# Splitting the second layer's token mixtures into nine and seven tiles in place of eight and eight

**Trace summary.** How to read it: one execution, slowest core, us unless ns; L and a number is a source line. 1 busy time by engine, 2 the same in 40 slices (tenths; PEclk the granted TensorE clock), 3 DMA queues, 4 the chain that set the end, 5 groups by cost and what they waited for, 6 DMA issues and landing times. The chain is left out here.

```text
span 2149.4 us, 36258 instructions
## 1 busy us (share of the span) xinstructions
PE 1770.1 (82%) x10514; PEld 834.1 (39%) x10516; DVE 1424.7 (66%) x2478; ACT 1111.6 (52%) x2246; POOL 382.2 (18%) x439
## 2 busy tenths in 40 slices
PE   3977899999999859648974499999999999847990
PEld 2962133333332349526962022222222222134990
DVE  5446766666663154454667989999999999254664
ACT  1533155555556525312531078888888888822450
POOL 1224000000000012326464200000000000005555
PEclk9987599999999969769987599999999999978995
DMA  5115500111100011133752111011011010001662
GB/s 189 33 33 180 137 17 16 29 30 30 30 15 1 23 30 35 35 131 105 202 166 71 19 29 25 18 26 27 18 25 27 18 25 18 1 1 40 186 192 72
DMA packets 119004, 123.75 MB, mean 58 GB/s; under 512 B 16321, under 2 KB 103617, under 8 KB 118162
## 3 DMA queue, kind: packets, MB, share of 16 engines
q1 hardware_dynamic: 105874, 92.41, 15.2%
q0 software_dynamic: 13056, 30.43, 5.1%
HBM read 76.45 MB, written 46.33 MB: 57 GB/s over the span
## 5 line engine op out<-in xcount | busy, mean ns | idle before, releaser
L511 ACT ACTIVATE a2s_probs<-a2s_ps_s 128x512 f32<-128x512 f32 x1024 | 534.8, 602 | 169.1 <-PE a2s_ps_s L421 168.0
L544 DVE TENSOR_REDUCE a2s_half_max<-a2s_ps_m 128x1 f32<-128x1024 f32 x512 | 596.6, 1217 | 33.6 <-PE a2s_ps_m L397 29.3
L511 ACT ACTIVATE a1s_probs<-a1s_ps_s 128x512 f32<-128x512 f32 x512 | 273.8, 600 | 259.6 <-PE a1s_ps_s L421 258.9
L544 DVE TENSOR_REDUCE a1s_half_max<-a1s_ps_m 128x1 f32<-128x1024 f32 x256 | 301.2, 1218 | 138.7 <-PE a1s_ps_m L397 138.7
L421 PE MATMUL a2s_ps_s<-a2s_sq,a2s_sk 64*128 64x512 f16 x1024 | 297.9, 386 | 19.9 <-ACT a2s_probs L511 18.2
L435 PE MATMUL a2s_ps_o<-a2s_probs,a2s_vh 128*32 128x512 f32 x2048 | 274.5, 608 | 0.8 <-ACT a2s_probs L511 0.7
L397 PE MATMUL a2s_ps_m<-a2s_mk,a2s_mq 64*128 64x512 f16 x1024 | 211.2, 401 | 57.1 <-DVE a2s_half_max L544 35.1
L435 PE MATMUL a1s_ps_o<-a1s_probs,a1s_vh 128*64 128x512 f32 x1024 | 248.8, 607 | 1.0 <-ACT a1s_probs L511 0.7
L421 PEld LDWEIGHTS a2s_ps_s<-a2s_sq,a2s_sk 64*128 64x128 f16 x1024 | 74.8, 93 | 321.3 <-ACT a2s_probs L511 290.7
L397 PE MATMUL a1s_ps_m<-a1s_mk,a1s_mq 96*128 96x512 f16 x512 | 171.6, 420 | 16.2 <-DMA a1s_mk<-parts_k 8.0
L421 PE MATMUL a1s_ps_s<-a1s_sq,a1s_sk 98*128 98x512 f16 x512 | 174.8, 386 | 9.0 <-ACT a1s_probs L511 9.0
(11 more groups left out here) (474 smaller groups left out, 2308.6 us busy)
## 6 DMA issues: line engine op xcount, KB each, us to landing
x_by_slot<-a1s_blank POOLq DMA_DIRECT2D x16, 512.0 KB, 12.5
m3g_x_in<-x_by_slot SPq DMA_DIRECT2D x32, 256.0 KB
y_by_expert<-m3e_y SPq DMA_DIRECT2D x32, 256.0 KB, 2.5
m4g_x_in<-x_by_slot SPq DMA_DIRECT2D x32, 256.0 KB, 3.1
y_by_expert<-m4e_y SPq DMA_DIRECT2D x32, 256.0 KB, 2.5
all_experts<-in_L_experts SPq DMA_DIRECT2D x1, 6144.0 KB, 17.5
all_experts<-in_L_w SPq DMA_DIRECT2D x1, 4104.0 KB
a2s_mq<-parts_q SPq DMA_DIRECT2D x128, 32.0 KB
```

What stands on the lines that cost most here:

```text
L511: act.activation(probs[:, q % SLOTS, :], ps_s[:, q % SBANKS, :], ACT.Exp, scale=scale).then_inc(exp_done, 1)
L544: dve.reduce_max(half_max[:, of, c // 2, c % 2:c % 2 + 1], ps_m[:, slot, :], AX.X).then_inc(m_used, 1)
```

**Starting point.**

- median of 3 runs: 2155.72 us (2152.4 to 2156.7)
- profiled execution, its own time: 2151.15 us
- its span: 2149.4 us
- busy: TensorE, VectorE, ScalarE, GpSimd: 82%, 66%, 52%, 18%
- granted TensorE clock, mean: 0.907
- m3: stores of expert groups, x32, first and last issued: 1010.6 and 1105.3 us
- m4: the same: 2004.0 and 2098.8 us
- store of a group, issue to landing (median): 2.5 us
- m3 and m4: first group brought in: 998.25 and 1991.95 us
- m4: last scatter of part 0 starts; VectorE's last shared-expert operation: 1985.66; 1990.78 us, 0.69 us long
- m4: last held gather starts; next phase's first and last gather start: 2093.24; 2103.58 and 2142.66 us
- the last gather of m4, start to landing, in the chain of waits: 2.53 us
- 16 zero fills of the x_by_slot tensors, 512 KB each, in the first attention: 203.0 to 236.3 us; GpSimd's next work there waits until 317.37 us

**Reference program.**

```python
def _L1_ffn_ref(x, router_w, router_bias, gate_w, up_w, down_w, sgate_w, sup_w, sdown_w):
    TOPK = 4
    flat = x.reshape(B * T, D)
    logits = flat.astype(jnp.float32) @ router_w.T + router_bias
    scores = jax.nn.softmax(logits, axis=-1)
    topk_scores, topk_idx = jax.lax.top_k(scores, TOPK)
    topk_scores = topk_scores / jnp.clip(topk_scores.sum(axis=-1, keepdims=True), 1e-12, None)
    h = jax.nn.silu(jnp.einsum('nd,ehd->neh', flat, gate_w)) * jnp.einsum('nd,ehd->neh', flat, up_w)
    expert_out = jnp.einsum('neh,edh->ned', h, down_w)
    sel = jnp.take_along_axis(expert_out, topk_idx[:, :, None], axis=1)
    out = (sel * topk_scores.astype(flat.dtype)[:, :, None]).sum(axis=1)
    out = out + jax.nn.silu(flat @ sgate_w.T) * (flat @ sup_w.T) @ sdown_w.T
    return out.reshape(B, T, D)

x = x + 0.5 * _L1_ffn_ref(_layernorm(x, axis=-1), ...)     # m3
x = x + _L1_attn_ref(_layernorm(x, axis=-1), ...)          # a2
x = x + 0.5 * _L1_ffn_ref(_layernorm(x, axis=-1), ...)     # m4
```

**Change tried.** Part 0 takes nine token tiles and part 1 seven. Counting the padding of each expert to full row tiles, part 0 has 68 row tiles (17 groups) and part 1 has 60 (15 groups); before, each had 64 (16 groups). The total stays 128 row tiles and 32 groups. Scatters go from 32 and 32 to 36 and 28, and so do the gathers of held rows and of the rest. The held gathers wait for 17 stored groups. The zero fill of the scatter targets goes from 16 DMAs of eight row tiles to 32 of four. One VectorE operation of the routing becomes two.

```diff
-BLANK = 8
+BLANK = 4
...
-        self.HELD = N // P // ms.PARTS * ms.K if ms.PARTS > 1 else 0
+        self.HELD = ms.part_ends[0] * ms.K if ms.PARTS > 1 else 0
...
-    return pool.indirect_dma_start(c.got[:, n, :], None, c.y_dram[n * c.parts // (NT * c.K)],
+    return pool.indirect_dma_start(c.got[:, n, :], None, c.y_dram[0 if n < c.HELD else -1],
                                    bass.IndirectOffsetOnAxis(ap=c.place[:, k, t:t + 1], axis=0))
...
-        self.PARTS = 2 if top > 1 else 1
-        most = (N * top // self.PARTS + experts * (P - 1)) // P
-        self.PART_TILES = -(-most // 4) * 4
-        self.TILES = self.PART_TILES * self.PARTS
+        self.part_ends = (9, NT) if top > 1 else (NT,)
+        self.PARTS = len(self.part_ends)
+        self.part_tokens = [slice(a, b) for a, b in zip((0,) + self.part_ends, self.part_ends)]
+        self.part_tiles = []
+        for tokens in self.part_tokens:
+            most = ((tokens.stop - tokens.start) * P * top + experts * (P - 1)) // P
+            self.part_tiles.append(-(-most // 4) * 4)
+        self.TILES = sum(self.part_tiles)
...
-            then(dve.tensor_scalar(count_i[:, :].rearrange("p (h e) -> p e h", h=PARTS),
-                                   upto[:, :, :].rearrange("p e (h t) -> p e h t", h=PARTS)[:, :, :, PT - 1],
-                                   float(P - 1), None, ALU.add))
+            for part, end in enumerate(ms.part_ends):
+                last = dve.tensor_scalar(count_i[:, part * E:(part + 1) * E], upto[:, :, end - 1], float(P - 1), None, ALU.add)
+            then(last)
...
     def scatter(self, pool, part):
-        for t in range(part * NT // self.ms.PARTS, (part + 1) * NT // self.ms.PARTS):
+        for t in range(NT)[self.ms.part_tokens[part]]:
             for k in range(self.ms.K):
                 pool.indirect_dma_start(self.x_slots[part], bass.IndirectOffsetOnAxis(ap=self.place[:, k, t:t + 1], axis=0),
                                         self.xn[:, t, :], None).then_inc(self.scattered[part], 16)
 
     def bring(self, sp, g, t_done):
-        part, first = g * 4 // self.ms.PART_TILES, g * 4 % self.ms.PART_TILES == 0
-        if first:
-            sp.wait_ge(self.scattered[part], 16 * self.ms.K * NT // self.ms.PARTS)
+        part = self.ms.part_of(4 * g)
+        tokens = self.ms.part_tokens[part]
+        if 4 * g == self.ms.first_tile(part):
+            sp.wait_ge(self.scattered[part], 16 * self.ms.K * (tokens.stop - tokens.start))
...
                 slots.scatter(pool, part)
 
             for par in range(2):
-                pool.wait_ge(stored[par], 16 * (ms.PART_TILES // 8))
+                pool.wait_ge(stored[par], 16 * ((ms.part_tiles[0] // 4 + 1 - par) // 2))
             for n in range(combine.HELD):
                 gather_row(pool, combine, n, n // ms.K, n % ms.K).then_inc(held, 16)
             pool.wait_ge(held, 16 * combine.HELD)
...
```

More of the change, by code:

```diff
@@ L651, in __init__ @@
         self.K, self.place, self.weight, self.y_dram, self.x_sb, self.got = ms.K, place, weight, y_dram, x_sb, got
-        self.parts = ms.PARTS
-        self.HELD = N // P // ms.PARTS * ms.K if ms.PARTS > 1 else 0
+        self.HELD = ms.part_ends[0] * ms.K if ms.PARTS > 1 else 0
         self.row_in = [sc.sem(f"row_in{t}") for t in range(NT)]
@@ L1091, in __init__, with part_of, first_tile @@
         self.name, self.E, self.K, self.F = name, experts, top, hidden
-        self.PARTS = 2 if top > 1 else 1
-        most = (N * top // self.PARTS + experts * (P - 1)) // P
-        self.PART_TILES = -(-most // 4) * 4
-        self.TILES = self.PART_TILES * self.PARTS
+        self.part_ends = (9, NT) if top > 1 else (NT,)
[6 more added lines that the diff above has]
+        self.TILES = sum(self.part_tiles)
+    def part_of(self, tile):
+        return next(i for i in range(self.PARTS) if tile < sum(self.part_tiles[:i + 1]))
+    def first_tile(self, part):
+        return sum(self.part_tiles[:part])
 def routing_phase(nc, prefix, ms, logits, softmax, place, lane, tile, weight, expert_row, ident, before, ones_bf,
@@ L1116, in routing_phase @@
         inv = sc.sb("inv", [P, NT])
-        PARTS, PT = ms.PARTS, NT // ms.PARTS
+        PARTS = ms.PARTS
         SEGS = PARTS * E
@@ L1169, in _ @@
                 pool.memset(ones_e[:, part * E:part * E + 1], 0.0)
-                pool.memset(first[:, :, part * PT:part * PT + 1], 0.0)
+                pool.memset(first[:, :, ms.part_tokens[part].start:ms.part_tokens[part].start + 1], 0.0)
             pool.memset(first[:, :, 0:1], 0.0).then_inc(consts, 1)
@@ L1248, in _ @@
                 then(dve.tensor_copy(steps_f[:, E:], tiles_i[:, E:]))
-                then(dve.tensor_scalar(steps_f[:, E:E + 1], steps_f[:, E:E + 1], float(ms.PART_TILES), None, ALU.add))
+                then(dve.tensor_scalar(steps_f[:, E:E + 1], steps_f[:, E:E + 1], float(ms.part_tiles[0]), None, ALU.add))
             adds = steps_f if PARTS > 1 else tiles_f
@@ L1263, in _ @@
                 dve.tensor_scalar(start[:, 0:E], start[:, 0:E], float(P), None, ALU.mult)
-                then(dve.tensor_scalar(start[:, E:], start[:, E:], float(P), -float(P * ms.PART_TILES), ALU.mult, ALU.add))
+                then(dve.tensor_scalar(start[:, E:], start[:, E:], float(P), -float(P * ms.part_tiles[0]), ALU.mult, ALU.add))
             else:
@@ L1271, in _ @@
                 for part in range(PARTS):
-                    tokens = slice(part * PT, (part + 1) * PT)
+                    tokens = ms.part_tokens[part]
                     last = dve.tensor_tensor(rank[:, tokens, :], rank[:, tokens, :],
-                                             start[:, part * E:(part + 1) * E].unsqueeze(1).to_broadcast([P, PT, E]), ALU.add)
+                                             start[:, part * E:(part + 1) * E].unsqueeze(1).to_broadcast([P, tokens.stop - tokens.start, E]), ALU.add)
                 then(last)
@@ L1359, in bring @@
     def bring(self, sp, g, t_done):
-        part, first = g * 4 // self.ms.PART_TILES, g * 4 % self.ms.PART_TILES == 0
-        if first:
-            sp.wait_ge(self.scattered[part], 16 * self.ms.K * NT // self.ms.PARTS)
+        part = self.ms.part_of(4 * g)
+        tokens = self.ms.part_tokens[part]
+        if 4 * g == self.ms.first_tile(part):
+            sp.wait_ge(self.scattered[part], 16 * self.ms.K * (tokens.stop - tokens.start))
         if g >= 4:
             sp.wait_ge(t_done, g - 3)
-        at = (g * 4 - part * self.ms.PART_TILES) * P
+        at = (g * 4 - self.ms.first_tile(part)) * P
         sp.dma_start(self.x_in[g % 4][:, :, :], self.x_slots[part][at:at + BANK, :].rearrange("(i p) d -> p i d", p=P))\
@@ L1574, in swiglu_experts_phase @@
         y_g = [y.rearrange("(g i p) d -> g p i d", i=4, p=P) for y in y_dram]
-        PART_GROUPS = ms.PART_TILES // 4
         def run_bodies(eng, one, after=0):
@@ L1597, in store @@
                 sp.wait_ge(y_copied, g + 3)
-                sp.dma_start(y_g[g // PART_GROUPS][g % PART_GROUPS], y[par][:, :, :])\
+                part = ms.part_of(4 * g)
+                sp.dma_start(y_g[part][g - ms.first_tile(part) // 4], y[par][:, :, :])\
                   .then_inc(stored[par], 16)
@@ L1967, in build @@
     y_dram = nc.dram_tensor("y_by_expert", [L0_MOE.TILES * P, D], F32, kind="Internal").ap()
[L1968 to L1971, removed]
+    y_parts = [nc.dram_tensor(f"y_by_expert{i}", [tiles * P, D], F32, kind="Internal").ap()
+               for i, tiles in enumerate(L1_MOE.part_tiles)]
+    x_slots = [nc.dram_tensor(f"x_by_slot{i}", [tiles * P, D], F32, kind="Internal").ap()
+               for i, tiles in enumerate(L1_MOE.part_tiles)]
     max_dram = nc.dram_tensor("max_rows", [2 * NT, P], FP16, kind="Internal").ap()
```

**Predicted.** GpSimd's indirect DMAs were taken to set the time only in the tail after m4, with other ends close behind elsewhere; -0.1 us after m3 and -1.3 us after m4 gave -1.4 us: 2154.5 us, range 2149.5 to 2160.5 us.

**Effect.** Slower: a run takes 0.54% more time than it did.

The changed kernel is slower. Its median is 2165.32 us (2164.26 to 2167.15) against 2154.06 us for the kernel before in the same runs. The ratio is 1.0054, with a 95% interval from 1.0036 to 1.0072; 0.54% is 11.6 us; the two medians lie 11.3 us apart. The forecast was 2154.5 us, with a range up to 2160.5 us. The kernel before varies by itself within 0.3%: of its 18 executions beside the experiments, ten took 2150.8 to 2153.5 us at a granted clock of 0.907 to 0.909 and eight took 2156.3 to 2157.7 us at 0.904 to 0.906; the changed kernels all had 0.903 to 0.906.

What follows compares the result with a forecast made beforehand.

Steps and rivals of the forecast that it cites:

- the slack of the held gathers: Experts phases: held gathers land at 1111.3 us against 1108.7 us for the last store; phases end 3.5 and 3.8 us later.
- dispatch: Before the experts: four more scatters add 5.1 us to GpSimd; the first group's load comes 0.9 us (m3) and 1.3 us (m4) later.
- The landing time: Last scatter before the experts and last held gather: each lands about 2.5 us after its start.
- The tails: After each mixture: four gathers fewer save GpSimd 5.1 us; after m3 only 3.6 us can be given back, VectorE being nearly full.
- The wait for one more group of experts: Experts phase: the held gathers start one group later, a group taking 3.05 us.
- The zero fills: Zero fills of the scatter targets: off the path by 80 us.
- the additional VectorE operation: Routing: the extra VectorE operation is negligible.
- The slower side: Scatters and held gathers land late beside experts' loads and stores; each phase ends about 7 us late, about 2162 us; chance 0.17.

**Why the prediction was wrong.**

**The main cause of the loss** is that both second-layer mixtures already ran at GpSimd's pace, and the nine-tile part starts GpSimd's chain of gathers about 5 us later in each (5.5 and 5.0 us in the profile, of which 2.6 and 2.9 us arise before the first group is brought in and 3.0 and 2.0 us by waiting for one more group). Between the first gather of the experts phase and the last one of the next phase GpSimd always has 64 gathers and one way out of the block; in the second mixture that took 88.6 us before and 89.0 us after. After the second mixture this whole delay reaches the end: +5.2 us. After the first, VectorE limits the next phase: the experts phase ends 10.2 us later, 3.9 us of it is made up where VectorE had waited for rows, and the loss there is +6.3 us. Together these are 11.5 us, against 11.6 us measured. The delay has two causes, each shown alone on the kernel before. Holding the gathers back by one group of experts cost 4.7 us (2158.53 us, ratio 1.0022, from 1.0013 to 1.0031). Four more scatters ahead of the experts, into a tensor that nothing reads, cost 5.8 us (2160.67 us, ratio 1.0027, from 1.0015 to 1.0039). Their sum is 10.5 us by the ratios and 12.4 us by the medians.

**The step that failed most: the slack of the held gathers.** The prediction took the last gather's landing (start plus 2.5 us) and compared it with the last store's landing; the phase was to end 3.5 and 3.8 us later. That gave the gathers 5.5 us to spare before the change. They had at most 0.6 and about 0.1 us: with only the held gathers' start put off, the last of them moved by 2.3 and 3.1 us and the phases' ends by 1.7 and 2.9 us. The comparison left out what follows the landing: the block stayed open for 5.3 us after it, with no packet on any DMA queue from 1112.5 us on. The phases ended 10.2 and 10.1 us later. The trace before had it: after the first mixture SyncE, its last store landed, still waited 0.7 us at the block's end, so the store was not what ended it (0.2 us after the second, about a tie). The distance from the last held gather to the next phase's first was 10.9 and 10.3 us there, and 10.3 us in both after the change. What made the 0.6 us of difference in the first mixture stays open.

**The second step: dispatch,** the phase in which GpSimd scatters the first part's rows. The forecast that four more scatters take 5.1 us and then end close to the shared expert was right: the last scatter started 5.0 us later in both mixtures, measured from the first. But the first group was forecast 0.9 and 1.3 us later and came 2.6 and 2.9 us later. Again the landing of the last scatter, 2.5 us after its start, was taken for what releases the load, where the load waits for the block's end: SyncE left 3.2 us after the last scatter's recorded end, but 0.5 us after VectorE's end when VectorE was last. The Trainium skill, "Perfetto Trace Analysis", section "DMA Instruction — SWDGE (GPSIMD)", says that the recorded end of such an instruction is the end of descriptor generation and not of the transfer. The trace agrees: a held gather recorded until 1111.21 us still moved packets after 1111.3 us.

**The landing time itself was right.** The gathers landed 2.5 us after their start, in the experts phase too. The Trainium skill, "DMA: Bandwidth & Descriptors", section "Anatomy of one DMA — SWDGE (gpsimd) path", gives 2.0 us plus bytes over 436,000, which is an estimate of 2.15 us for 64 KB; the trace has 2.2 us for the scatters and 2.5 us for the gathers, and the measured values stand.

**The tails were right.** Four gathers fewer were to give back 5.1 us at the end of the kernel and 3.6 us after the first mixture, where VectorE has no more idle time. They gave back 4.9 and 3.9 us. With nine and seven tiles but only 32 gathers held, the second mixture took as long as with 36 (205.8 against 205.9 us): moving gathers from one side of the block's end to the other gains nothing where GpSimd limits both. The wait for one more group of experts, put at 3.05 us, took 3.0 and 2.0 us. The zero fills were off the path, as forecast, and the additional VectorE operation cost 0.1 us in each mixture.

**The slower side was foreseen for another reason.** The prediction gave it 0.17 and put it down to gathers and scatters landing late beside the experts' traffic, with each phase about 7 us later; by its own terms that makes 2161.0 us, where it says about 2162 us. With SyncE in place of GpSimd waiting for them, they were seen landed 2.5 us after the last start; nothing landed late.

In the profiled pair another 1.6 us lies outside the mixtures (13.1 us of span against 11.5 us). The measured ratio is accounted for without it, but the match of 11.5 and 11.6 us is closer than the data can vouch for: the kernel before by itself varies between 2150.8 and 2157.7 us, the profiled executions start m3 anywhere between 951.4 and 955.8 us, and the time from m3's last add to m4's first scatter was 792.7 to 793.4 us in the three kernels with nine and seven tiles and 790.9 to 792.0 us in the three with eight and eight. Where that part comes from stays open.

**What to carry to other kernels.**

Before work is moved to an engine that "has slack", look at how long the others wait for it at the end of the block and not at when its last transfer lands: here waits of 0.7 and 0.2 us went with at most 0.6 us of slack, where the landing times suggested 5.5 us. A later start of a serial chain counts in full, and shifting pieces of the chain from one phase to the next gives nothing back while the same engine limits both. For an uneven split to pay, the larger part's extra preparation and the later release of its results would both have to be hidden, and here neither was.

**What the runs showed of the hardware.**

GpSimd needs long to leave a block after indirect DMAs. In dispatch the block ended 3.2 us after the last scatter's recorded end, and in the profile after the change no packet moved from 998.6 us on, for the last 1.9 us of it; where VectorE was last, the block ended 0.5 us after it. At the end of the experts phase it ended 5.3 us after the landing where GpSimd waited for the gathers, with empty DMA queues meanwhile, and 5.2 us after the last gather's recorded end where SyncE waited in its place; there the last packets moved within the first 1.5 us. What GpSimd does in this time, whether it waits by itself for its transfers, and why it is longer in one block than in the other, stays open; no run took its way out apart. Letting another engine wait for the landing ended each phase 1.7 us earlier, about the 1.6 us that lie between the recorded end of the last gather and its landing.
